# TensorE works on the identity until W lands, and ScalarE and VectorE take W's pieces and x in another order

## Chip, core and metric

One core of one Trainium2 chip. The time is device microseconds of one execution of the whole kernel; lower is better. The kernel before has a median of 739.07 us over 3 runs (739.04 to 739.59).

## What is computed

x has 128 batches of 64 rows and 1024 features, float32. Each batch has its own low-rank adapter, picked by an index:

```python
base_out = jnp.einsum('bti,oi->bto', x, W) + b
A = lora_As[adapter_mapping]
Bm = lora_Bs[adapter_mapping]
lora_h = jnp.einsum('bti,bir->btr', x, A)
lora_out = jnp.einsum('btr,bro->bto', lora_h, Bm)
return base_out + lora_out * SCALING
x = x + _L0_cond_ref(x, itok_B_0_23, ...)
```

W is 1024 x 1024, the adapters have rank 16, SCALING is 2.

## The kernel before, in words

The rows of x (8192) are cut into 64 tiles of 128, and two tiles make a pair, so there are 32 pairs. For each pair a 2 x 2 scheme of seven products (Strassen's, in Winograd's form) takes the place of eight: halves of x's pair of tiles and of its features against quarters of W and their sums. The products are called by their left and right operands: A11_B11, S1_T1, A12_B21, A22_T4, S2_T2, S4_B22, S3_T3. Every operand is split into a high part (float32r, a rounded copy) and a low part (the rest), and each product takes three matmuls for a step: high x high, high x low, low x high.

**The preparation**, which the change is about, runs once, on the program's five engines side by side:

- SP issues the loads: two quarters of W (into `W_lands`), pair 0 of x in eight blocks (`x_blk`, four for each tile, L248), the slots, the other two quarters of W (into `out_sb` and `held`, buffers that the main loop uses later, L276), then the adapters A and B of pair 0, and x and A of pair 1.
- POOL sets the constants (L324 to L338): ident (two instructions) and seven others; each raises `constants_set` by one. Later it takes pair 0's four sums of x (`x_sum_done`, L347), as soon as both tiles are turned, and then the low parts of six operands of x (L353).
- PE turns W's quarters into PSUM by matmuls against ident (`turn_W`, L768), in halves h = 0 and 1 of 8 matmuls each, and forms the sums T1, T2, T3, T4 by matmuls with minus_ident that take another operand off (`take_off`, L778: four matmuls for a half). Each half raises `W_set`. A take_off needs the other operand's high and low parts, so PE waits for their `W_lo_done` (`split`, L784).
- ACT copies each half from PSUM to its high part (`W_high`, L433; waits for `W_set`), the operands of x likewise (`x_high`, L374; waits for `x_turned_done` or `x_sum_done`), and A (`A_high`, L380 and L382).
- DVE subtracts: `W_low` (L626) for each half of W, `A_difference` (L492), `A_low` (L500); it transposes x's two tiles (`turn_x`, L471, one instruction for each tile) and prepares two rows of the bias in `B_split` (L635, L638).

Each engine works in program order, so the order in which the calls are written decides what waits behind what. `AT` numbers the 14 halves of W in the order in which PE makes them: A11_B11 (0, 1), S1_T1 (2, 3), S4_B22 (4, 5), then A12_B21 and S2_T2 in turn (6 to 9), then S3_T3 and A22_T4 in turn (10 to 13). The quarters B11, B12, B22, B21 land in this order.

**The main loop** (`windows`) goes through 32 windows, one for a pair, each with seven products and the small adapter matmuls on PE, while ACT and DVE copy out, sum, and prepare the next pair. Its first product (L672) waits for `W_lo_done` of S3_T3's first half, for x_lo of A11_B11 and for the first A_low (`operands_of`). DVE enters the main loop only when POOL has done all six x_lo of pair 0 (L653).

Of the kernel before, what the change touches and what calls it, by code (L numbers as in the profile page):

```python
# [12 lines left out]
P = 128  # L13
# [11 lines left out]
A11_B11, S1_T1, A12_B21, A22_T4, S2_T2, S4_B22, S3_T3 = range(7)  # L25
# [11 lines left out]
def cond_resid_lora(nc, x, slot_of_batch, W, bias, lora_As, lora_Bs, out):  # L37
    BATCHES, T, K = x.shape
    O = W.shape[0]
    SLOTS, _, R = lora_As.shape  # L40
    Q = 32
    NQ = P // Q
# [12 lines left out]
    C = OH // P  # L55
    BANK = 512
    CONSTANTS = 9
    PEELED = 2
    assert PER == 2 and RR == Q and OH == BANK and (PAIRS - 2 * PEELED) % 2 == 0

# [9 lines left out]
    with ExitStack() as ctx:  # L70
        def sb(name, shape, dt=F32):
            return ctx.enter_context(nc.sbuf_tensor(name, shape, dt))

        def sem(name):
            return ctx.enter_context(nc.semaphore(name))
# [26 lines left out]
        ident = sb("ident", [P, P])  # L102
# [4 lines left out]
        acc = ctx.enter_context(nc.psum_tensor("acc", [P, 8, BANK], F32))  # L107
# [31 lines left out]
        constants_set = sem("constants_set")  # L139
# [32 lines left out]
        def windows(eng, window):  # L172
            for p in range(PEELED):
                window(p, p % 2)
            with eng.Fori(PEELED // 2, (PAIRS - PEELED) // 2) as i:
                for b in range(2):
                    window(i * 2 + b, b)
            for p in range(PAIRS - PEELED, PAIRS):
                window(p, p % 2)
# [4 lines left out]
        def reused(p):  # L184

            return not isinstance(p, int) or p >= 1
# [23 lines left out]
        def right_hi(i, kt=slice(None)):  # L210
            if i in TA_OF:
                return TA_hi[:, TA_OF[i], kt, 0:OH]
            return TB_hi[:, TB_OF[i], kt]

        def x_source(i):
            return {
                A11_B11: x_turned[:, 0, 0:UH], A12_B21: x_turned[:, 0, UH:U],
                A22_T4: x_turned[:, 1, UH:U], S3_T3: x_turned[:, 1, 0:UH],
                S1_T1: x_sum[:, 0], S2_T2: x_sum[:, 1], S4_B22: x_sum[:, 2],
            }[i]  # L220
# [16 lines left out]
        def W_piece(i, h):  # L237
            bank = W_BANK[i] + 2 * h
            return acc[:, bank:bank + 2]
# [69 lines left out]
        def _(pool):  # L309
# [18 lines left out]
            for where, value in (  # L328
# [9 lines left out]
                pool.memset(where, value).then_inc(constants_set, 1)  # L338
            assert done[0] == CONSTANTS


            pool.wait_ge(constants_set, CONSTANTS)
            pool.wait_ge(x_turned_done, 2)
# [20 lines left out]
        def _(act):  # L364
            def x_high(i, p):
                if i in (A11_B11, A12_B21):
                    act.wait_ge(x_turned_done, p * 2 + 1)
                elif i == A22_T4:
                    act.wait_ge(x_turned_done, p * 2 + 2)
                else:  # L370
                    act.wait_ge(x_sum_done, p * 4 + {S1_T1: S1, S3_T3: S3, S2_T2: S2, S4_B22: S4}[i] + 1)
                if reused(p):
                    act.wait_ge(product_done, (p - 1) * PRODUCTS + i + 1)
                nc.scalar.activation(x_hi[:, i], x_source(i), ACT.Copy).then_inc(x_hi_done, 1)  # L374

            def A_high(p):
                act.wait_ge(A_loaded, (p + 1) * (16 * 2 * PER))
                if reused(p):
                    act.wait_ge(product_done, (p - 1) * PRODUCTS + A22_T4 + 1)
                nc.scalar.activation(A_columns(0, 0), A_of(0), ACT.Copy).then_inc(A_hi_done, 1)  # L380
                act.wait_ge(A_diff_done, p + 1)
                nc.scalar.activation(A_columns(1, 0), A_of(1), ACT.Copy).then_inc(A_hi_done, 1)  # L382
# [48 lines left out]
            def W_high(i, h):  # L431
                act.wait_ge(W_set, AT[i, h] + 1)
                nc.scalar.activation(right_hi(i, slice(2 * h, 2 * h + 2)), W_piece(i, h), ACT.Copy  # L433
                                     ).then_inc(W_hi_done, 1)

            for n in range(2):
                act.dma_start(B_raw[P - Q + n:P - Q + n + 1, 0, :], bias_dram).then_inc(bias_loaded, 16)
            act.wait_ge(constants_set, CONSTANTS)
            nc.scalar.activation(minus_ident[:, :], ident[:, :], ACT.Copy, scale=-1.0).then_inc(minus_done, 1)
# [3 lines left out]
            nc.scalar.activation(B_split[BIAS, 0], B_raw[BIAS, 0], ACT.Copy).then_inc(bias_done, 1)  # L443
            W_high(S1_T1, 0)
            W_high(S1_T1, 1)
            for i in (A11_B11, S1_T1, A12_B21, A22_T4):
                x_high(i, 0)
            W_high(S4_B22, 0)
            W_high(S4_B22, 1)
            W_high(A12_B21, 0)  # L450
            W_high(S2_T2, 0)
            W_high(A12_B21, 1)
            W_high(S2_T2, 1)
            A_high(0)
            x_high(S2_T2, 0)
            x_high(S4_B22, 0)
            W_high(S3_T3, 0)
            W_high(A22_T4, 0)
            W_high(S3_T3, 1)
            W_high(A22_T4, 1)  # L460
            windows(act, window)
    
        @block.vector
        def _(dve):
            def turn_x(p):
                for n in range(2):
                    dve.wait_ge(x_blk_loaded[n], (p + 1) * (16 * NQ))
                    if reused(p):
                        dve.wait_ge(x_hi_done, p * PRODUCTS)
                        dve.wait_ge(x_lo_done, p * PRODUCTS)  # L470
                    nc.vector.transpose(x_turned[:, n].rearrange("p u (r b) e -> p (u r) e b", r=NQ),  # L471
                                        x_blk[:, n].rearrange("p u r (a e) -> p (u r) e a", e=E)
                                        ).then_inc(x_turned_done, 1)
# [15 lines left out]
            def A_difference(p):  # L489
                dve.wait_ge(A_loaded, (p + 1) * (16 * 2 * PER))  # L490
                second = A_raw[:, 1, :, KH * R:KT * R]
                nc.vector.tensor_tensor(second, second, A_raw[:, 1, :, 0:KH * R], ALU.subtract  # L492
                                        ).then_inc(A_diff_done, 1)
# [129 lines left out]
            def W_low(i, h):  # L623
                dve.wait_ge(W_hi_done, AT[i, h] + 1)
                kt = slice(2 * h, 2 * h + 2)
                nc.vector.tensor_tensor(W_lo[:, i, kt], W_piece(i, h), right_hi(i, kt).bitcast(F32), ALU.subtract  # L626
                                        ).then_inc(W_lo_done, 1)

            W_low(A11_B11, 0)
            W_low(A11_B11, 1)  # L630
            W_low(S1_T1, 0)
            W_low(S1_T1, 1)
            turn_x(0)
            dve.wait_ge(bias_done, 1)
            nc.vector.scalar_tensor_tensor(B_split[BIAS, 1], B_split[BIAS, 0].bitcast(F32), bias_part[BIAS, 0:1],  # L635
                                           B_raw[BIAS, 0], ALU.mult, ALU.add).then_inc(bias_done, 1)
# [4 lines left out]
            W_low(S4_B22, 1)  # L641
            W_low(A12_B21, 0)
            W_low(S2_T2, 0)
            W_low(A12_B21, 1)
            A_difference(0)
            W_low(S2_T2, 1)
            A_low(0)
            W_low(S3_T3, 0)
# [8 lines left out]
        def _(pe):  # L657
# [105 lines left out]
            def turn_W(n, i, h):  # L763

                pe.wait_ge(W_loaded[n], 16)
                for kt in range(2 * h, 2 * h + 2):
                    for c in range(C):
                        last = pe.matmul(  # L768
                            acc[:, W_BANK[i] + kt, P * c:P * (c + 1)],
                            W_nat[n].rearrange("p c (u k e) -> p c u e k", u=UH, e=E)[:, c, kt // E, kt % E],  # L770
                            ident[:, :], start=c == 0, stop=True, skip_group_check=True)
                return last

            def take_off(i, other, h):

                for kt in range(2 * h, 2 * h + 2):
                    for part in (right_hi(other, kt), W_lo[:, other, kt]):
                        last = pe.matmul(acc[:, W_BANK[i] + kt], minus_ident[:, :], part, start=False, stop=True,  # L778
                                         skip_group_check=True)
                return last  # L780

            def split(i, h):

                pe.wait_ge(W_lo_done, AT[i, h] + 1)  # L784

            pe.wait_ge(constants_set, CONSTANTS)
            for h in range(2):
                turn_W(B11, A11_B11, h).then_inc(W_set, 1)
            for h in range(2):
                turn_W(B12, S1_T1, h)  # L790
                split(A11_B11, h)
                if h == 0:
                    pe.wait_ge(minus_done, 1)
                take_off(S1_T1, A11_B11, h).then_inc(W_set, 1)
            for h in range(2):
# [32 lines left out]
```

## Time and profile before

| | |
|---|---|
| median of 3 runs | 739.07 us (739.04 to 739.59) |
| the profiled execution | 739.53 us, its span 737.7 us |
| PE busy | 720.6 us (98%) |
| DVE busy | 583.6 us (79%) |
| ACT busy | 372.7 us (51%) |
| POOL busy | 107.9 us (15%) |
| first product starts | 40.39 us after the span's start |

Times within the span count from its start. A float32 matmul on ident shows as two records, so that the 24 matmuls that turn the first three halves stand as x48. A row of the timeline gives an instruction's start, its length, and in brackets the idle time of its engine before it, with what ended that. In rows the names L626 and so on are lines of the kernel before.

### The profile page before, as it was taken

What the parts mean: (1) busy time and instruction counts of PE and PEld (TensorE: products, weight loads), DVE (VectorE), ACT (ScalarE), POOL (GpSimd) and SP (SyncE); (2) the same over time, 40 slices, a digit from 0 to 9 for tenths busy, and PEclk for the clock granted to TensorE, in tenths of its full rate; (3) what the DMA queues carried; (4) which work ended last, traced back from release to release, by engine and by line L of the source; (5) the groups of instructions that cost most, each with busy time, mean ns of one, the idle gap of its engine ahead of it and who ended that gap; (6) DMA issues with size and microseconds to landing.
All of it is one profiled execution on the core that took longest, in us unless ns stands there. A gap on an engine that the chain in (4) does not pass through costs nothing.

```text
span 737.7 us, 18701 instructions
## 1 busy us (share of the span) xinstructions
PE 720.6 (98%) x5792; PEld 718.0 (97%) x5792; DVE 583.6 (79%) x971; ACT 372.7 (51%) x624; POOL 107.9 (15%) x148
## 2 busy tenths in 40 slices
PE   6699999999999999999999999999999999999997
PEld 6689999999999999999999999999999999999997
DVE  1798778877877887787788788788778778877874
ACT  3575444555544555554455555445555444555541
POOL 1611101111110111111011111011111101111110
PEclk9999999999999999999999999999999999999999
DMA  9335788997778898788889878878977787996754
GB/s 284 87 77 118 144 183 175 188 186 151 163 165 164 172 189 172 156 164 160 169 183 185 159 163 171 160 165 191 185 150 171 164 160 170 194 180 145 166 152 128
DMA packets 227817, 121.92 MB, mean 165 GB/s; under 512 B 206931, under 2 KB 207444, under 8 KB 227798
## 3 DMA queue, kind: packets, MB, share of 16 engines
q0 software_dynamic: 18000, 65.54, 39.4%
q1 hardware_dynamic: 209794, 56.13, 39.1%
q8 instruction: 10, 0.16, 0.1%
q14 instruction: 9, 0.07, 0.0%
q10 hardware_dynamic: 4, 0.01, 0.0%
HBM read 88.09 MB, written 33.55 MB: 165 GB/s over the span
## 4 chain that ended last, share of the span: by engine, by line
PE 96%; DVE 1%; DMA 1%; ACT 1%; POOL 0%; issue 0%; POOLq 0%
PE acc L672 31%; PE acc L679 30%; PE acc L676 29%; PE acc L708 4%; PE acc L768 2%; DMA W_lands<-in_L_cond_W 1%; DVE W_lo L626 1%; PE acc L778 1%; PE acc L759 0%; POOL x_sum L347 0%; DVE x_turned L471 0%; ACT TA_hi L433 0%; DVE TA_hi L500 0%; ACT x_hi L374 0%; ACT TB_hi L433 0%
## 5 line engine op out<-in xcount | busy, mean ns | idle before, releaser
L676 PE MATMUL acc<-W_lo,x_hi 128*128 128x256 f32 x1784 | 356.8, 282 | 0.0
L676 PEld LDWEIGHTS acc<-W_lo,x_hi 128*128 128x128 f32 x1784 | 295.4, 195 | 0.0
L672 PE MATMUL acc<-TA_hi,x_hi 128*128 128x256 f32 (+1 forms) x1024 | 219.7, 295 | 0.8 <-DVE W_lo L626 0.8
L679 PE MATMUL acc<-TA_hi,x_lo 128*128 128x256 f32 (+1 forms) x1024 | 213.2, 288 | 0.0
L395 ACT COPY held<-acc 128x512 f32<-128x512 f32 x127 | 74.6, 587 | 204.1 <-PE acc L679 204.1
L672 PEld LDWEIGHTS acc<-TA_hi,x_hi 128*128 128x128 f32 x1024 | 167.5, 195 | 1.2 <-DVE W_lo L626 1.2
L679 PEld LDWEIGHTS acc<-TA_hi,x_lo 128*128 128x128 f32 x1024 | 160.9, 196 | 0.0
L537 DVE TENSOR_TENSOR out_sb<-acc,held 128x512 f32<-128x512 f32 x126 | 86.8, 689 | 83.8 <-PE acc L708 43.9
L679 PE MATMUL acc<-TB_hi,x_lo 128*128 128x256 f32 x760 | 153.0, 283 | 0.0
L672 PE MATMUL acc<-TB_hi,x_hi 128*128 128x256 f32 x760 | 152.9, 282 | 0.0
L388 ACT ACTIVATE B_split<-B_raw 32x2048 fp32r<-32x2048 f32 x64 | 122.6, 1916 | 0.8
L672 PEld LDWEIGHTS acc<-TB_hi,x_hi 128*128 128x128 f32 x760 | 120.2, 195 | 0.0
L679 PEld LDWEIGHTS acc<-TB_hi,x_lo 128*128 128x128 f32 x760 | 119.7, 195 | 0.0
L374 ACT ACTIVATE x_hi<-x_sum 128x512 fp32r<-128x512 f32 x96 | 60.2, 628 | 78.8 <-PE acc L679 75.9
L318 POOL DMA_DIRECT2D out_sb<-in_x x62 | 55.6, 897 | 237.9 <-DVE out_sb L537 237.0
L320 POOL DMA_DIRECT2D out<-out_sb x62 | 34.2, 552 | 357.1 <-DMA out_sb<-in_x 350.9
L486 DVE TENSOR_TENSOR x_lo<-x_turned,x_hi 128x512 fp32r<-128x512 f32 x125 | 83.2, 686 | 1.0
L374 ACT ACTIVATE x_hi<-x_turned 128x512 fp32r<-128x512 f32 x128 | 81.1, 634 | 3.2 <-DVE x_turned L471 2.4
L471 DVE STREAM_TRANSPOSE x_turned<-x_blk 128x1024 f32<-128x1024 f32 x64 | 75.6, 1220 | 0.1
L507 DVE TENSOR_TENSOR B_split<-B_raw,B_split 32x2048 fp32r<-32x2048 f32 x32 | 73.0, 2281 | 2.6 <-ACT B_split L388 1.6
L486 DVE TENSOR_TENSOR x_lo<-x_sum,x_hi 128x512 fp32r<-128x512 f32 x93 | 63.6, 684 | 0.0
L401 ACT COPY h_parts<-acc 128x64 f32<-128x64 f32 x128 | 27.0, 211 | 52.1 <-PE acc L679 52.1
(64 smaller groups left out, 439.1 us busy)
## 6 DMA issues: line engine op xcount, KB each, us to landing
x_blk<-in_x SPq DMA_DIRECT2D x256, 128.0 KB, 6.0
out<-out_sb POOLq DMA_DIRECT2D x63, 512.0 KB, 4.0
out_sb<-in_x POOLq DMA_DIRECT2D x62, 512.0 KB, 6.1
A_raw<-in_L_cond_lora_As SPq DMA_DIRECT2D x128, 64.0 KB, 3.8
B_raw<-in_L_cond_lora_Bs SPq DMA_DIRECT2D x128, 64.0 KB, 2.1
W_lands<-in_L_cond_W SPq DMA_DIRECT2D x2, 1024.0 KB, 6.3
out_sb<-in_L_cond_W SPq DMA_DIRECT2D x1, 1024.0 KB, 5.5
held<-in_L_cond_W SPq DMA_DIRECT2D x1, 1024.0 KB, 7.9
```

The costliest lines, as they stand in the source:

```text
L318: pool.dma_start(out_sb[:, n], tile_of(x_tiles, p, n), accum_op=ALU.add).then_inc(added[n], 16)
L320: pool.dma_start(tile_of(out_tiles, p, n), out_sb[:, n]).then_inc(stored[n], 16)
L374: nc.scalar.activation(x_hi[:, i], x_source(i), ACT.Copy).then_inc(x_hi_done, 1)
L388: nc.scalar.activation(B_split[where:where + Q], B_raw[0:Q], ACT.Copy).then_inc(B_hi_done, 1)
L395: return nc.scalar.copy(held[:, HELD_OF[what]].rearrange("p (h o) -> p h o", h=2), slot(at)[:, :, 0:OQ])
L471: nc.vector.transpose(x_turned[:, n].rearrange("p u (r b) e -> p (u r) e b", r=NQ), x_blk[:, n].rearrange("p u r (a e) -> p (u r) e a", e= ...
L486: nc.vector.tensor_tensor(x_lo[:, i], x_source(i), x_hi[:, i].bitcast(F32), ALU.subtract).then_inc(x_lo_done, 1)
L507: nc.vector.tensor_tensor(B_split[Q:2 * Q], B_raw[0:Q], B_split[0:Q].bitcast(F32), ALU.subtract).then_inc(B_lo_done, 1)
L537: nc.vector.tensor_tensor(out_sb[:, n, first:first + OH].rearrange("p (h o) -> p h o", h=2), slot(at)[:, :, 0:OQ], held[:, HELD_OF[what]]. ...
L672: pe.matmul(acc[:, 2 * at + n, 0:OQ + n * h_columns], left(x_hi, i, kt), columns(i, kt, n, h_columns), start=first and kt == 0, stop=False ...
L676: pe.matmul(acc[:, 2 * at + n, 0:OQ], left(x_hi, i, kt), W_lo[:, i, kt, OQ * n:OQ * (n + 1)], start=False, stop=False, skip_group_check=no ...
L679: last = pe.matmul(acc[:, 2 * at + n, 0:OQ + n * h_columns // 2], left(x_lo, i, kt), columns(i, kt, n, h_columns // 2), start=False, stop= ...
```

## The change

PE waits only for ident (two of the nine constants) and then multiplies ident by ident 18 times into PSUM bank 7, which nothing reads; the wait for all constants moves to the first take_off. DVE turns x's first tile ahead of W_low of S1_T1's second half and the second tile behind it, where both stood behind; A_difference moves up by one place. ACT takes W_high of S4_B22 (B22) ahead of x_high of S1_T1, A12_B21 and A22_T4; of these, A22_T4 moves on behind S2_T2's first half, and x_high of S2_T2 and S4_B22 move behind all of W.

```diff
--- before.py
+++ after.py
@@ -55,6 +55,8 @@
     C = OH // P
     BANK = 512
     CONSTANTS = 9
+    IDENT_SET = 2
+    WARM_UP = 18
     PEELED = 2
     assert PER == 2 and RR == Q and OH == BANK and (PAIRS - 2 * PEELED) % 2 == 0
 
@@ -443,27 +445,29 @@
             nc.scalar.activation(B_split[BIAS, 0], B_raw[BIAS, 0], ACT.Copy).then_inc(bias_done, 1)
             W_high(S1_T1, 0)
             W_high(S1_T1, 1)
-            for i in (A11_B11, S1_T1, A12_B21, A22_T4):
-                x_high(i, 0)
+            x_high(A11_B11, 0)
             W_high(S4_B22, 0)
             W_high(S4_B22, 1)
+            x_high(S1_T1, 0)
+            x_high(A12_B21, 0)
             W_high(A12_B21, 0)
             W_high(S2_T2, 0)
+            x_high(A22_T4, 0)
             W_high(A12_B21, 1)
             W_high(S2_T2, 1)
             A_high(0)
-            x_high(S2_T2, 0)
-            x_high(S4_B22, 0)
             W_high(S3_T3, 0)
             W_high(A22_T4, 0)
             W_high(S3_T3, 1)
             W_high(A22_T4, 1)
+            x_high(S2_T2, 0)
+            x_high(S4_B22, 0)
             windows(act, window)
     
         @block.vector
         def _(dve):
-            def turn_x(p):
-                for n in range(2):
+            def turn_x(p, tiles=range(2)):
+                for n in tiles:
                     dve.wait_ge(x_blk_loaded[n], (p + 1) * (16 * NQ))
                     if reused(p):
                         dve.wait_ge(x_hi_done, p * PRODUCTS)
@@ -629,8 +633,9 @@
             W_low(A11_B11, 0)
             W_low(A11_B11, 1)
             W_low(S1_T1, 0)
+            turn_x(0, [0])
             W_low(S1_T1, 1)
-            turn_x(0)
+            turn_x(0, [1])
             dve.wait_ge(bias_done, 1)
             nc.vector.scalar_tensor_tensor(B_split[BIAS, 1], B_split[BIAS, 0].bitcast(F32), bias_part[BIAS, 0:1],
                                            B_raw[BIAS, 0], ALU.mult, ALU.add).then_inc(bias_done, 1)
@@ -641,8 +646,8 @@
             W_low(S4_B22, 1)
             W_low(A12_B21, 0)
             W_low(S2_T2, 0)
+            A_difference(0)
             W_low(A12_B21, 1)
-            A_difference(0)
             W_low(S2_T2, 1)
             A_low(0)
             W_low(S3_T3, 0)
@@ -783,13 +788,17 @@
 
                 pe.wait_ge(W_lo_done, AT[i, h] + 1)
 
-            pe.wait_ge(constants_set, CONSTANTS)
+
+            pe.wait_ge(constants_set, IDENT_SET)
+            for _ in range(WARM_UP):
+                pe.matmul(acc[:, 7, 0:P], ident[:, :], ident[:, :], start=True, stop=True)
             for h in range(2):
                 turn_W(B11, A11_B11, h).then_inc(W_set, 1)
             for h in range(2):
                 turn_W(B12, S1_T1, h)
                 split(A11_B11, h)
                 if h == 0:
+                    pe.wait_ge(constants_set, CONSTANTS)
                     pe.wait_ge(minus_done, 1)
                 take_off(S1_T1, A11_B11, h).then_inc(W_set, 1)
             for h in range(2):
```

On ACT, from the high parts of S1_T1 on, before (TA_hi and TB_hi are high parts of W, x_hi those of x; TB_hi x2 are the two halves of S4_B22):

```order
L433 ACTIVATE TA_hi<-acc 128x2x512 x2
L374 ACTIVATE x_hi<-x_turned 128x512
L374 ACTIVATE x_hi<-x_sum 128x512
L374 ACTIVATE x_hi<-x_turned 128x512 x2
L433 ACTIVATE TB_hi<-acc 128x1024 x2
L433 ACTIVATE TA_hi<-acc 128x2x512
```

and now:

```order
L435 ACTIVATE TA_hi<-acc 128x2x512 x2
L376 ACTIVATE x_hi<-x_turned 128x512
L435 ACTIVATE TB_hi<-acc 128x1024 x2
L376 ACTIVATE x_hi<-x_sum 128x512
L376 ACTIVATE x_hi<-x_turned 128x512
L435 ACTIVATE TA_hi<-acc 128x2x512
L435 ACTIVATE TB_hi<-acc 128x1024
L376 ACTIVATE x_hi<-x_turned 128x512
```

The first x_hi that reads x_sum (S1_T1) stood ahead of B22's two halves and now stands behind them.

On DVE, from the start to the second half of S2_T2, before (W_lo are low parts of W):

```order
L626 TENSOR_TENSOR W_lo<-acc,TA_hi 128x1024 x4
L471 STREAM_TRANSPOSE x_turned<-x_blk 128x16x2x32 x2
L635 SCALAR_TENSOR_TENSOR B_split<-B_split,bias_part,B_raw 2x1024
L638 TENSOR_SCALAR B_split<-B_split 2x1024
L626 TENSOR_TENSOR W_lo<-acc,TB_hi 128x1024 x2
L626 TENSOR_TENSOR W_lo<-acc,TA_hi 128x1024
L626 TENSOR_TENSOR W_lo<-acc,TB_hi 128x1024
L626 TENSOR_TENSOR W_lo<-acc,TA_hi 128x1024
L492 TENSOR_TENSOR A_raw<-A_raw 128x2x64
L626 TENSOR_TENSOR W_lo<-acc,TB_hi 128x1024
```

and now:

```order
L630 TENSOR_TENSOR W_lo<-acc,TA_hi 128x1024 x3
L475 STREAM_TRANSPOSE x_turned<-x_blk 128x16x2x32
L630 TENSOR_TENSOR W_lo<-acc,TA_hi 128x1024
L475 STREAM_TRANSPOSE x_turned<-x_blk 128x16x2x32
L640 SCALAR_TENSOR_TENSOR B_split<-B_split,bias_part,B_raw 2x1024
L643 TENSOR_SCALAR B_split<-B_split 2x1024
L630 TENSOR_TENSOR W_lo<-acc,TB_hi 128x1024 x2
L630 TENSOR_TENSOR W_lo<-acc,TA_hi 128x1024
L630 TENSOR_TENSOR W_lo<-acc,TB_hi 128x1024
L496 TENSOR_TENSOR A_raw<-A_raw 128x2x64
L630 TENSOR_TENSOR W_lo<-acc,TA_hi 128x1024
L630 TENSOR_TENSOR W_lo<-acc,TB_hi 128x1024
```

The first tile's transpose went in front of the fourth W_lo; the bias rows (L640, L643) still stand between the second tile and B22's W_lo.

## Rows read from the trace of the kernel before

**Rows 1.** Busy time by stage, main loop: stretch, length, busy us (x instructions) per engine, clock, DMA

```profile
40.40:720.00 679.60, 679.60 (x5521) 679.60 (x5522) 555.10 (x936) 351.78 (x598) 88.86 (x123) 1.00 0.80 166
```

**Rows 2.** Timeline of TensorE: start us, us, engine line operation out<-in xcount [idle before <-releaser]

```profile
6.00 8.56 PE L768 MATMUL acc<-ident,W_lands 128*128 128x128 f32 x48 [6.00 <-DMA W_lands<-in_L_cond_W]
...
17.13 0.48 PE L778 MATMUL acc<-TA_hi,minus_ident 128*128 128x512 f32 x1
...
18.14 3.92 PE L768 MATMUL acc<-ident,out_sb 128*128 128x128 f32 x32
21.90 2.05 PE L768 MATMUL acc<-ident,held 128*128 128x128 f32 x16
29.26 0.79 PE L778 MATMUL acc<-TA_hi,minus_ident 128*128 128x512 f32 x1 [5.31 <-DVE W_lo L626]
...
31.13 2.64 PE L768 MATMUL acc<-ident,held 128*128 128x128 f32 x16
...
40.39 0.54 PE L672 MATMUL acc<-TA_hi,x_hi 128*128 128x256 f32 x2 [0.79 <-DVE W_lo L626]
```

**Rows 3.** TensorE by stretch: length, busy us (x records), granted clock, DMA share, GB/s

```profile
6.00:12.00 6.00, 6.00 (x28) 1.00 1.25 277
29.20:32.40 3.20, 3.14 (x10) 0.50 0.77 175
733.00:734.00 1.00, 0.65 (x6) 1.00 0.97 397
735.00:736.00 1.00, 0.00 (x0) 0.80 0.50 170
```

**Rows 4.** Timeline of ACT in the preparation

```profile
18.34 1.02 ACT L433 ACTIVATE TA_hi<-acc 128x1024 fp32r<-128x1024 f32 x1 [1.78 <-PE acc L778]
...
25.37 0.63 ACT L374 ACTIVATE x_hi<-x_sum 128x512 fp32r<-128x512 f32 x1 [2.93 <-POOL x_sum L347]
...
33.80 1.03 ACT L433 ACTIVATE TA_hi<-acc 128x1024 fp32r<-128x1024 f32 x1 [1.41 <-PE acc L768]
```

**Rows 5.** Timeline of DVE, preparation and first window

```profile
19.39 1.23 DVE L626 TENSOR_TENSOR W_lo<-acc,TA_hi 128x1024 fp32r<-128x1024 f32 x1 [1.58 <-ACT TA_hi L433]
20.53 2.36 DVE L471 STREAM_TRANSPOSE x_turned<-x_blk 128x1024 f32<-128x1024 f32 x2
...
24.25 1.64 DVE L638 TENSOR_SCALAR B_split<-B_split 2x1024 fp32r<-2x1024 f32 x1
27.98 2.36 DVE L626 TENSOR_TENSOR W_lo<-acc,TB_hi 128x1024 fp32r<-128x1024 f32 x2 [2.09 <-ACT TB_hi L433]
...
37.34 1.85 DVE L500 TENSOR_TENSOR TA_hi<-A_raw,TA_hi 128x256 fp32r<-128x256 f32 x2
39.12 1.21 DVE L626 TENSOR_TENSOR W_lo<-acc,TB_hi 128x1024 fp32r<-128x1024 f32 x1
...
43.65 0.68 DVE L486 TENSOR_TENSOR x_lo<-x_turned,x_hi 128x512 fp32r<-128x512 f32 x1
...
53.10 0.81 DVE L515 TENSOR_REDUCE h_rows<-h_parts 64x32 f32<-64x128 f32 x2 [0.97 <-ACT h_parts L401]
...
58.51 0.75 DVE L500 TENSOR_TENSOR TA_hi<-A_raw,TA_hi 128x256 fp32r<-128x256 f32 x2
```

**Rows 6.** Timeline of POOL in the preparation

```profile
1.18 0.29 POOL L326 TENSOR_SCALAR_AFFINE_SELECT ident<-ident 128x128 f32<-128x128 f32 x1 [0.24 <-POOL ident L324]
...
37.40 2.94 POOL L353 TENSOR_TENSOR x_lo<-x_sum,x_hi 128x512 fp32r<-128x512 f32 x2 [2.26 <-ACT x_hi L374]
```

**Rows 7.** Timeline of SP, the queue that issues the loads

```profile
1.79 8.67 SPq L248 DMA_DIRECT2D x_blk<-in_x  x8
...
11.08 0.39 SPq L276 DMA_DIRECT2D out_sb<-in_L_cond_W  x1
```

**Rows 8.** DMA issues of the page: out<-in, count, KB each, median us to landing

```profile
out_sb<-in_L_cond_W SPq DMA_DIRECT2D x1, 1024.0 KB, 5.5
```

**Rows 9.** The x_blk tile up to 12 us, its eight loads

```profile
DMA to landing us min/median/max: 3.8/5.8/7.7
```

## Prediction

> **What bounds the kernel now.** I read the busy time by stage first. From 40.40 us to 720 us TensorE is busy for 679.60 of 679.60 us [rows 1]: the main loop is bound by TensorE alone, and nothing in the diff touches it. So the change is worth what it takes off the time before the first product, which starts at 40.39 [rows 2]. TensorE's timeline comes next: before 40.39 it waits 5.31 us ahead of the take-off matmuls of S2's first half, released by a W_lo of DVE [rows 2]. ACT's and DVE's timelines follow that wait back [rows 4, 5]. B22's transposes end near 21.9 [rows 2], but DVE only gets to B22's low part at 27.98, having waited 2.09 us for ACT's high part [rows 5]; and ACT stood 2.93 us in front of x_hi of S1, waiting for POOL's first sum, with B22's high parts queued behind it [rows 4]. TensorE's pace is read by counting records: 28 in the 6.00 us from 6.00 [rows 3], 0.214 us each, against 32 from 18.14 to 21.90 [rows 2], 0.1175 each. That is 1.2 GHz and then 2.4 GHz, although the clock column says 1.00 for the first stretch. After the 5.31 us wait the granted clock was 0.50 for 3.2 us [rows 3], and four take-off matmuls took 1.87 us (29.26 to 31.13) where they take 1.01 (17.13 to 18.14) [rows 2].
>
> **The warm-up.** 18 matmuls are 36 records. ident is set at 1.18 + 0.29 = 1.47 [rows 6], so they start near 1.6, some 4.4 us before W's first transpose does today [rows 2]. The cost before the clock rises is bounded by the two rises of the trace: 6.0 us of work before the first, 3.2 us before the second [rows 3]. I take 4.6 us, the middle, since the two are equally near. Then 4.6 / 0.214 = 21.5 records run slowly, 14.5 at 0.1175 take 1.7 us, and W's first transpose starts at 7.9, not 6.00. With 3.2 us it would be 7.27, with 6.0 us 8.54. The filler thus overruns W's landing by about 2 us, and has to earn this back. From there all runs at 2.4 GHz: 64 records x 0.1175 = 7.52 and eight take-offs 2 x 1.01, so B22's transposes start at 17.44 against 18.14 [rows 2]. **Gain so far 0.7 us** (1.33 to 0.06). B22 is there: issued at 11.08 [rows 7], 5.5 us to landing [rows 8].
>
> The Trainium skill ("TensorE: Matmul & The Clock Gate", Part 1) says that the point at which the clock rises is tied to time and not to a number of matmuls, and shifts from run to run against the kernel's start. By it the runs would spread over the three cases above, 733.3 to 734.5; if 28 slow records were a fixed price, as in this one trace, each run would give 734.5. The 0.55 us between the three times of before speak for the page.
>
> **x's tiles between W's pieces (DVE).** The take-offs of S1's halves start at 17.44 - 1.01 = 16.43 and, 16 records and 1.01 earlier, 13.54. ACT follows 1.21 later (17.13 to 18.34 [rows 2, 4]) and DVE 1.05 after ACT (18.34 to 19.39 [rows 4, 5]): W_lo of S1's first half at 15.80, and behind it, 1.14 later [rows 5], x's first tile at 16.94, for 1.18 (two take 2.36 [rows 5]). S1's second half is ready at 16.43 + 1.21 + 1.05 = 18.69, so the tile fits into a wait and costs nothing. Were x late, that W_lo would be; but the last x block is issued by 1.79 + 8.67 = 10.46 [rows 7] and lands at most 7.7 later [rows 9], at 18.2, before the second tile's turn at 18.69 + 1.14 = 19.83; the first tile's blocks are the four ahead of it. From the start of the second tile's transpose to the end of the bias rows the trace has 24.25 + 1.64 - 20.53 - 1.18 = 4.18 [rows 5]: DVE is free at 24.01.
>
> **B22 ahead of x's sums (ACT).** B22's halves are turned by 17.44 + 2 x 1.88 = 21.2, and ACT now takes them before it waits for POOL's sum, about 1.02 each [rows 4], done by 22.5. So ACT no longer decides; DVE's bias rows do. W_lo of B22 starts at 24.01 against 27.98 and the take-offs of S2 1.28 later (27.98 to 29.26 [rows 5, 2]), at **25.29 against 29.26**. TensorE's wait in front of them shrinks from 5.31 us to some 2, and I take it that the clock stays up.
>
> **The rest of the chain.** Take-offs 1.01, 16 transposes 2.05 [rows 2]: A12_B21's second half is turned at 28.35 (33.80 before [rows 4]). ACT 28.38, DVE 1.05 later at 29.43. A_difference now stands ahead of this W_lo, where DVE waits anyway, so S2's second half follows at 30.57; its take-offs end before ACT is free for it. A_low starts at 31.71 and takes until S3's W_lo the 1.78 us of the trace (37.34 to 39.12 [rows 5]): 33.49. TensorE follows 1.27 later (39.12 to 40.39 [rows 5, 2]): first product at **34.76, which is 5.63 us earlier**. A_low is the term I know least: 1.85 us for two with POOL busy beside it [rows 5, 6], 0.75 in the main loop [rows 5]. Its place changes from x_lo of S2 to x_lo of A12 and A22 on POOL. Bounds: 1.1 less, or, if each of the two waited for a whole POOL instruction of 1.47 (2.94 for two [rows 6]), 3.7 and so 1.9 more. I keep 1.85, since POOL is as busy there: its four sums and six x_lo follow x's second tile, as before.
>
> **What is late next.** x_hi of S2 and S4 now come behind all of W on ACT: near 35.0 and 35.6. POOL's two x_lo (2.94 us [rows 6]) end near 38.5, and only then does DVE enter the main loop, 3.8 us behind TensorE's start against 43.65 - 40.39 = 3.26 before [rows 5, 2]. DVE then waits 0.97 us for h_parts in the first window [rows 5], which covers the 0.5. S2's product itself starts four products later, at 3.03 us each (679.6 us for 32 windows of 7 products [rows 1]), near 46.9. On SP the loads of B and of x's next tiles are released earlier, with the bias rows and the transposes; none is on the path. The later wait for all constants costs nothing: ACT's minus_ident is done before.
>
> **Sum.** The profiled execution took 739.53 us (span 737.72): 739.53 - 5.63 = **733.9 us**. The median of the runs, 739.07, is 0.46 below the profiled one; the clock's phase is in both, so I do not subtract that as well. A difference under 0.2% (1.5 us) is about what a measurement of this kernel cannot tell from no change.
>
> **Rivals.**
> 1. *The clock falls in the new wait.* The gap of some 2 us stays. For: at the end of the span the granted clock fell between 735 and 736 (mean 0.80 [rows 3]), about 2 us after the last product, which ended near 733.65 [rows 3]. Against: after B21's first half at 23.95 it fell only behind the 5.31 us wait. Price: take-offs 1.87 for 1.01, transposes 2.67 (31.13 to 33.80 [rows 2, 4]) for 2.08: 1.45 us, so 735.35. Chance 0.22.
> 2. *The filler does not lift the clock.* It multiplies an identity, mostly zeros, and the trace shows no such work. Then it runs to 1.6 + 36 x 0.214 = 9.3, W's turning starts as slowly as before, 3.3 us later, and B22's transposes start at 21.44, 4.0 later than in my sum: 737.9, no difference that can be told from the median. Against: the gate saw W's transposes, the same instruction with the same ident. Chance 0.05.
> 3. *Slower: the clock falls and does not come back before the main loop.* After the 2 us wait the preparation goes on with short waits, each time with TensorE idle. If these hold it at 1.2 GHz, the eight take-offs on the way to S3 cost 8 x 0.215 = 1.7 more on top of the 1.45, and each product at that clock costs 3.03 more (twice the time of one). With one product the gain of 5.63 is gone; with two it is 739.53 - 5.63 + 3.15 + 6.06 = 743.1. Against: after the one fall of the trace the clock was back within 3.2 us [rows 3]. Chance 0.03.
>
> **How the numbers follow.** The forecast has 0.70; its own range is 732.8 to 735.8, from the bounds of A_low and of the clock's rise. The two low bounds together give 733.9 - 1.1 - 0.6 = 732.2; rival 1 with the late rise gives 735.35 + 0.64 = 736.0. The range is 732.1 to 736.2, and leaves out rivals 2 and 3 and some corners of the first two. Forecast and rival 1 are faster, 0.92; rival 2 is the same, 0.05; rival 3 slower, 0.03.
>
> **What would show it.** TensorE's timeline should have 36 records of ident on ident from about 1.6, their pace doubling after 3 to 6 us, W's first transpose at 7.3 to 8.5 and B22's at 17.4. ACT should have no wait for POOL ahead of B22's high parts; DVE should go from the bias rows straight into B22's W_lo near 24; the wait of TensorE there should be near 2 us with the clock at 1.00 behind it; and the first product should start near 34.8, with a busy main loop behind it. I am wrong if the clock column shows 0.50 after 24, if DVE waits for ACT at B22, or if A_low takes 3 us.

## The result, and the profile after

The changed kernel has a median of 733.38 us (733.03 to 733.72, 4 runs) against 739.16 us (739.04 to 739.59, 4 runs) beside it: ratio 0.9919, interval 0.9906 to 0.9932. That is 5.8 us less; 733.9 was forecast, in a range of 732.1 to 736.2. The profiled execution took 733.03 us, span 731.2 us.

TensorE's timeline of the changed kernel, to be held against [rows 2]; columns as there:

```profile
1.52 5.71 PE L794 MATMUL acc<-ident 128*128 128x128 f32 x36 [1.52 <-POOL ident L328]
7.07 5.82 PE L773 MATMUL acc<-ident,W_lands 128*128 128x128 f32 x48
...
15.45 0.48 PE L783 MATMUL acc<-TA_hi,minus_ident 128*128 128x512 f32 x1
...
17.51 4.04 PE L773 MATMUL acc<-ident,out_sb 128*128 128x128 f32 x32 [0.89 <-DMA out_sb<-in_L_cond_W]
21.39 2.05 PE L773 MATMUL acc<-ident,held 128*128 128x128 f32 x16
24.41 0.50 PE L783 MATMUL acc<-TA_hi,minus_ident 128*128 128x512 f32 x1 [0.97 <-DVE W_lo L630]
...
25.44 2.04 PE L773 MATMUL acc<-ident,held 128*128 128x128 f32 x16
...
33.98 0.54 PE L677 MATMUL acc<-TA_hi,x_hi 128*128 128x256 f32 x2 [0.88 <-DVE W_lo L630]
```

The filler's 36 records start at 1.52, W's first transpose at 7.07 (6.00 before, 7.9 forecast), B22's at 17.51 (18.14, forecast 17.44). TensorE had been free for B22 0.89 us earlier and waited for its landing, which the forecast had taken as done by 16.6. The wait ahead of S2's take-offs is 0.97 us in place of 5.31, the take-offs start at 24.41 (29.26, forecast 25.29) and the first product at 33.98: **6.41 us earlier** than the 40.39 of before, where 5.63 had been forecast.

The same kernel by stretch (length, TensorE's busy time and records, granted clock, DMA):

```profile
1.50:4.50 3.00, 2.98 (x14) 1.00 0.89 257
4.60:7.07 2.47, 2.47 (x25) 1.00 1.05 396
24.00:33.90 9.90, 7.94 (x40) 1.00 0.47 107
34.00:725.00 691.00, 691.00 (x5616) 1.00 0.79 165
```

14 records fit into the first 3.00 us (0.214 us each, 1.2 GHz) and 25 into the 2.47 us behind (2.4 GHz): the clock rose after some 3 us of filler. From 24 to the first product it stays at 1.00, where the kernel before had 0.50 [rows 3], and the main loop is busy throughout, 691.00 of 691.00 us, as in [rows 1].

ACT's timeline, against [rows 4]:

```profile
16.66 1.02 ACT L435 ACTIVATE TA_hi<-acc 128x1024 fp32r<-128x1024 f32 x1 [1.78 <-PE acc L783]
...
19.70 1.03 ACT L435 ACTIVATE TB_hi<-acc 128x1024 fp32r<-128x1024 f32 x1 [1.37 <-PE acc L773]
21.59 1.02 ACT L435 ACTIVATE TB_hi<-acc 128x1024 fp32r<-128x1024 f32 x1 [0.86 <-PE acc L773]
22.57 0.63 ACT L376 ACTIVATE x_hi<-x_sum 128x512 fp32r<-128x512 f32 x1
...
27.52 1.03 ACT L435 ACTIVATE TA_hi<-acc 128x1024 fp32r<-128x1024 f32 x1 [0.33 <-PE acc L773]
```

B22's two high parts (19.70, 21.59) now wait for TensorE only, and x_hi of S1 behind them (22.57) no longer waits: POOL's sum is there. DVE's timeline, against [rows 5]:

```profile
17.71 1.23 DVE L630 TENSOR_TENSOR W_lo<-acc,TA_hi 128x1024 fp32r<-128x1024 f32 x1 [0.42 <-ACT TA_hi L435]
18.85 1.24 DVE L475 STREAM_TRANSPOSE x_turned<-x_blk 128x1024 f32<-128x1024 f32 x1
...
21.44 1.65 DVE L643 TENSOR_SCALAR B_split<-B_split 2x1024 fp32r<-2x1024 f32 x1
23.13 2.35 DVE L630 TENSOR_TENSOR W_lo<-acc,TB_hi 128x1024 fp32r<-128x1024 f32 x2
...
30.85 1.94 DVE L504 TENSOR_TENSOR TA_hi<-A_raw,TA_hi 128x256 fp32r<-128x256 f32 x2
32.71 1.21 DVE L630 TENSOR_TENSOR W_lo<-acc,TB_hi 128x1024 fp32r<-128x1024 f32 x1
```

x's second tile stands behind the fourth W_lo, the bias rows end at 23.09, and B22's W_lo starts at 23.13 without a wait: VectorE's bias rows set this point, as forecast (24.01). A_low takes 1.94 us (1.85 forecast) with POOL at work beside it:

```profile
29.79 2.71 POOL L355 TENSOR_TENSOR x_lo<-x_turned,x_hi 128x512 fp32r<-128x512 f32 x2
```

### The profile page after: what moved, and what is told of

Same layout as the page of the kernel before. It is cut to its first block, busy times and chain, and to the rows that moved or that the text cites. A ratio compares the mean times of both kernels' runs of the same rounds, so it can differ in the third digit from the quotient of the medians.

```text
span 731.2 us, 18772 instructions
## 1 busy us (share of the span) xinstructions
PE 722.1 (99%) x5828; PEld 719.3 (98%) x5828; DVE 584.1 (80%) x971; ACT 373.0 (51%) x624; POOL 107.6 (15%) x148
## 4 chain that ended last, share of the span: by engine, by line
PE 97%; DVE 2%; ACT 0%; issue 0%; POOL 0%; POOLq 0%
PE acc L677 31%; PE acc L684 30%; PE acc L681 29%; PE acc L713 4%; PE acc L773 1%; PE acc L794 1%; DVE W_lo L630 1%; PE acc L783 0%; PE acc L764 0%; ACT TA_hi L435 0%; DVE TA_hi L504 0%; DVE B_split L643 0%; DVE B_split L640 0%; DVE x_turned L475 0%; DVE out_sb L600 0%
```

## The experiments

Three chips were used, and the kernel before has medians of 739.6 to 739.9 on them; so each kernel stands beside the runs of before on its own chip.

| run | median us (runs) | before there | ratio and interval | first product in its trace | from W_lo to it |
|---|---|---|---|---|---|
| e1_filler_only | 739.16 (11) | 739.71 | 0.9996 (0.9987 to 1.0005) | 38.78 | 21.09 |
| e2_no_filler | 734.12 (5) | 739.71 | 0.9923 (0.9909 to 0.9936) | 35.22 | 16.26 |
| e3_act_order_only | 736.79 (6) | 739.71 | 0.9964 (0.9952 to 0.9977) | 36.96 | 17.74 |
| e4_x_turn_only | 739.52 (11) | 739.71 | 0.9993 (0.9984 to 1.0002) | 39.42 | 20.76 |
| after_again | 734.08 (5) | 739.89 | 0.9921 (0.9908 to 0.9935) | 34.71 | 16.75 |
| e5_clock_kept | 737.52 (7) | 739.89 | 0.9976 (0.9965 to 0.9988) | 38.43 | 20.07 |
| e10_filler_and_kept | 738.09 (11) | 739.89 | 0.9977 (0.9968 to 0.9986) | 38.12 | 20.04 |
| e6_filler_12 | 732.65 (4) | 739.89 | 0.9908 (0.9893 to 0.9923) | 33.37 | 16.68 |
| after_third | 734.20 (5) | 739.63 | 0.9926 (0.9912 to 0.9939) | 34.79 | 16.77 |
| no_filler_again | 734.27 (5) | 739.63 | 0.9925 (0.9912 to 0.9939) | 35.53 | 16.26 |
| e9_bias_first_filler_12 | 731.94 (4) | 739.63 | 0.9897 (0.9882 to 0.9912) | 32.25 | 14.92 |
| e11_bias_first_clock_kept | 731.50 (4) | 739.63 | 0.9887 (0.9872 to 0.9902) | 33.01 | 15.17 |

The last two columns are of the profiled execution alone. Its own time less the first product's start is nearly constant: 739.53 - 40.39 = 699.14 before, 733.03 - 33.98 = 699.05 after, and between 698.9 and 699.6 in all others but e4 (740.06 - 39.42 = 700.64). So the first product's start is the whole of the change's effect; what e4 adds is told below.

The last column is the span from the start of W_lo of S1_T1's second half to the first product. The filler, and the moment at which the clock rises, move the start of this span; the two orders, and a later fall of the clock, move its length. It is 40.39 - 19.39 = 21.00 us before [rows 2, 5] and 33.98 - 17.71 = 16.27 after, where the forecast had 34.76 - 18.69 = 16.07. In e2 and no_filler_again, which have both orders and no filler, it is 16.26 in each: **the two orders take off 4.7 us** while the clock stays up, with the filler and without it. In the two traces of the change in which the clock falls, it is 16.75 and 16.77.

**The parts alone.** The filler without the orders:

```diff
-            pe.wait_ge(constants_set, CONSTANTS)
+            pe.wait_ge(constants_set, IDENT_SET)
+            for _ in range(WARM_UP):
+                pe.matmul(acc[:, 7, 0:P], ident[:, :], ident[:, :], start=True, stop=True)
...
```

> The kernel before with the 18 matmuls on ident alone; ScalarE's and VectorE's orders as before. Theory (the filler is worth what W's turning gains, and the rest of the preparation follows it one for one): in the trace of the change the high part of S1_T1's second half starts at 16.66 against 18.34, 1.7 us earlier, so the first product comes at 38.7 and the time is 1.2 to 1.7 us under the kernel before, 737.4 to 737.9; TensorE's wait ahead of S2's take-offs stays near 4 us and the granted clock falls to 0.50 in or behind it. Rival (the filler only moves the slow stretch: it overruns W's landing and gives nothing back): 739, first product at 40.0 or later.

In the trace the first product is at 38.78, where theory had 38.7, and that run took 737.94 us. But that is the fastest of the 11 runs, which go to 740.28; their median, 739.16, is the rival's 739 and does not differ from before within the interval. TensorE's timeline, and the stretch with the clock:

```profile
27.57 0.50 PE L780 MATMUL acc<-TA_hi,minus_ident 128*128 128x512 f32 x1 [3.84 <-DVE W_lo L628]
...
28.78 3.38 PE L770 MATMUL acc<-ident,held 128*128 128x128 f32 x16
...
38.78 0.54 PE L674 MATMUL acc<-TA_hi,x_hi 128*128 128x256 f32 x2 [0.79 <-DVE W_lo L628]
```

```profile
28.40:31.70 3.30, 3.30 (x16) 0.50 0.89 188
```

TensorE waits 3.84 us ahead of the take-offs, the clock falls 0.8 us behind this wait, and B21's second half (16 records) takes 3.38 us where it takes 2.04 at 2.4 GHz. Theory held for the one trace and failed for the median.

The orders without the filler:

```diff
-    WARM_UP = 18
+    WARM_UP = 0
```

> The change without its 18 matmuls (none instead). Theory (the two orders are most of the gain, and do not need the filler): W is turned as before, the low part of S1_T1's second half starts at 19.39, and from there to the first product the 16.27 us of the change's trace: 35.7, 4.7 us before the kernel before; 734.4 to 734.9, 1.0 to 1.7 us over the change. The clock stays at 1.00 from 12 us on. Rival (the filler is most of it): 737 or more.

734.12, where 734.4 to 734.9 was expected: the two orders carry nearly all of the gain. VectorE's W_lo of S1_T1's second half, TensorE's wait and its first product:

```profile
18.96 1.23 DVE L630 TENSOR_TENSOR W_lo<-acc,TA_hi 128x1024 fp32r<-128x1024 f32 x1 [0.43 <-ACT TA_hi L435]
...
25.65 0.50 PE L783 MATMUL acc<-TA_hi,minus_ident 128*128 128x512 f32 x1 [2.14 <-DVE W_lo L630]
...
35.22 0.54 PE L677 MATMUL acc<-TA_hi,x_hi 128*128 128x256 f32 x2 [0.88 <-DVE W_lo L630]
```

The wait is 2.14 us, and the clock was still at 1.00 from 26 us to 35 us. Run again beside the change on one chip:

> The changed kernel once more, to stand beside the next one on one chip. Theory: 733.0 where the clock stays up, 734.3 where it falls in the wait of 1.0 to 1.8 us ahead of S2's take-offs (as in one trace so far); median 733.4 to 734.1.

> The change without the 18 matmuls, on the same chip as the change. Theory now (the two orders carry the gain; 18 matmuls overrun W's landing and give back what they earn): within 0.4 us of the change. The prediction had 0.7 us between them, 1.3 at most.

734.20 (733.81 to 734.65) and 734.27 (733.73 to 734.66): the medians of the two differ by 0.07 us, which is no difference. Five runs each, spread over 0.8 and 0.9 us, do not show that the 18 matmuls are worth exactly nothing; over all chips the median is 733.86 for the 14 runs of the change and 734.24 for the 10 without the matmuls. In the two traces the first product is at 34.79 and 35.53, but the one is the fastest of its five runs and the other the second slowest.

Each order alone:

```diff
+            x_high(A11_B11, 0)
+            W_high(S4_B22, 0)
+            W_high(S4_B22, 1)
+            x_high(S1_T1, 0)
...
```

> The kernel before with ScalarE's new order alone. Theory (ScalarE's wait for POOL's sum ahead of B22 was the costly one; then VectorE's bias rows are the bound): W_lo of B22 right behind the bias rows at 25.9 and not at 27.98, take-offs of S2 near 27.2, first product near 36.8: 3.5 us under the kernel before, 735.5; the clock may stay up, as TensorE's wait is then 3.2 us and not 5.3. If the clock still falls: 737. Rival (x's operands are then late for the first product or POOL): no gain.

736.79, between the two cases of theory (735.5 with the clock up, 737 with it down). B22's W_lo starts right behind the bias rows, as expected:

```profile
25.75 2.36 DVE L628 TENSOR_TENSOR W_lo<-acc,TB_hi 128x1024 fp32r<-128x1024 f32 x2
```

In this trace TensorE waited 3.26 us ahead of S2's take-offs and the clock fell at 28.5.

```diff
             W_low(S1_T1, 0)
+            turn_x(0, [0])
             W_low(S1_T1, 1)
-            turn_x(0)
+            turn_x(0, [1])
```

(A_difference is moved as in the change, too.)

> The kernel before with VectorE's new order alone (x's tiles between the low parts of S1_T1, A_difference one place earlier). Theory: both tiles are turned 1.14 us earlier, and POOL's sum, x_hi of S1, B22's high part and all behind follow: 1.1 to 1.3 us under the kernel before, 737.8 to 738.0; TensorE's wait near 4.2 us, with the granted clock at 0.50 behind it. Rival (the tile delays the low part of S1_T1's second half, and with it W): no gain or 0.5 us slower.

No gain in the median, and a spread from 737.99 to 740.41. The trace shows two losses. The take-offs of S2 start 1.85 us earlier than before (27.41 against 29.26; 0.73 of this is W_lo of S1_T1's second half at 18.66 and not 19.39, as the clock rose earlier), but the two A_low take 2.89 us where they took 1.85, with POOL's low parts of the sums beside them:

```profile
35.34 2.89 DVE L500 TENSOR_TENSOR TA_hi<-A_raw,TA_hi 128x256 fp32r<-128x256 f32 x2
...
35.23 2.72 POOL L353 TENSOR_TENSOR x_lo<-x_sum,x_hi 128x512 fp32r<-128x512 f32 x2 [1.93 <-ACT x_hi L374]
```

And the 1 us that the first product still came earlier (39.42 against 40.39) did not arrive. TensorE by stretch, of this kernel:

```profile
27.40:30.70 3.30, 3.29 (x11) 0.50 0.86 190
30.80:39.40 8.60, 6.08 (x30) 1.00 0.06 14
39.42:40.90 1.48, 1.48 (x11) 1.00 0.60 97
41.00:44.30 3.30, 3.30 (x17) 0.50 0.22 35
```

The clock fell twice: at the end of the 4.19 us wait, and once more at 41 us, inside the main loop, after a stretch in which TensorE was busy 6.08 of 8.60 us, the last 1.81 us ahead of the first product idle. 17 records in 3.30 us stand against 11 in the 1.48 us just before: at that pace they take 2.3. So about 1.0 us is lost in the rows shown, the larger part of the 1.5 by which 700.64 exceeds 699.14. It is close to the third rival, in another kernel than the one forecast: the clock did come back, but it fell again in the main loop.

**The clock by itself.** If the fall is a cost of its own, filling the wait must give it back:

```diff
                 turn_W(B21, A12_B21, h).then_inc(W_set, 1)
+                if h == 0:
+                    split(S1_T1, 1)
+                    for _ in range(18):
+                        pe.matmul(acc[:, 7, 0:P], ident[:, :], ident[:, :], start=True, stop=True)
                 split(S4_B22, h)
```

> The kernel before with 18 matmuls of ident on ident put into TensorE's 5.3 us wait ahead of S2's first take-offs (into a PSUM bank that is read by then); nothing else is changed. Theory (the fall of the clock in that wait is a cost of its own, here and where the filler or one order was tried alone): clock at 1.00 from its first rise to the end of the products, the four take-offs in 1.0 us and not 1.87, first product 1.45 us earlier; 1.4 to 2 us under the kernel before, and a narrower spread. Rival (ScalarE and VectorE set the pace there whatever the clock): no gain.

737.52 against 739.89, ratio 0.9976: 2.4 us by the medians (1.8 by the ratio, 0.9 to 2.6 by its interval), with no other change. The first product of the trace, at 38.43, is 1.96 us earlier than before, but 1.03 of this is W_lo of S1_T1's second half at 18.36 and not 19.39, ahead of the filled wait; from there to the first product the trace has 20.07 us for 21.00, so the fall costs about 0.9 us. In the trace the clock stays up through the filled wait and behind it:

```profile
22.75:27.50 4.75, 4.18 (x38) 1.00 0.32 85
28.20:31.10 2.90, 2.87 (x21) 1.00 0.96 216
```

The spread did not narrow as a whole: five of the seven runs lie within 737.29 to 737.63, the others at 738.32 and 739.53. With the filler ahead of W as well (`WARM_UP`, and 14 in place of 18 in the wait):

> The filler alone (old orders), and 14 more matmuls of ident on ident in TensorE's wait of 3.8 us ahead of S2's take-offs. Theory (the filler's 1.7 us earlier start of the first product was lost to the clock, which fell in that wait): clock at 1.00 throughout, first product near 37.4, 736.0 to 736.6, so 2.5 to 3 us under the filler alone. Rival (the filler alone gains nothing for another reason, in the main loop): the same 739 as the filler alone.

Missed: 738.09, not 736.0 to 736.6. The clock is at 1.00 throughout the trace, but the first product is at 38.12, not 37.4, and the ratio is that of the filled wait without the filler (0.9977 and 0.9976). Six of the 11 runs have a mean granted clock below 1.000, so the clock was not held up in all; but the five at 1.000 lie at 737.27 to 738.09, and the five of e5 at 1.000 lie at 737.29 to 737.63. So the filler alone did not only lose to the clock: with the clock up, 18 matmuls are still worth nothing that shows.

**The change again, and its own wait.**

> The changed kernel as it is, beside the others on one chip. Theory: 733.4, with no fall of the granted clock between its rise and the end of the products; against the version without the 18 matmuls (734.12 on its chip) the filler is then worth about 0.7 us. Rival: the filler is worth nothing once the orders are changed, 734.1.

734.08 (733.03 to 734.33), the rival's number. In this trace the first rival came true. TensorE by stretch:

```profile
22.90:24.60 1.70, 0.00 (x0) 1.00 0.44 116
25.60:28.90 3.30, 3.30 (x17) 0.50 0.86 195
```

A wait of 1.76 us lies behind B21's first half, and the clock falls within a microsecond of its end. The first product came at 34.71, which is 0.73 later than in the trace with the clock up, and not the 1.45 forecast for the fall. Up to A_low the fall costs about what was forecast (32.61 against 30.85, of which 0.24 is there before the fall, so 1.5), but A_low, now later, found POOL done and took 0.75 us in place of 1.94:

```profile
32.61 0.75 DVE L504 TENSOR_TENSOR TA_hi<-A_raw,TA_hi 128x256 fp32r<-128x256 f32 x2
```

The change's third trace (after_third) is alike: wait 2.11, clock at 0.50 from 25.7 us, A_low 0.75, first product 34.79. The 14 runs of the change fall into three groups by their mean granted clock: 1.000 in three (733.03 to 733.13), 0.998 in four (733.62 to 733.81; the two traces with the fall are among these), 0.999 in seven (733.91 to 734.65). No run of the last group was traced, and its 0.999 does not mean the same fall: the traces of e2 and no_filler_again have 0.999 as well, with the clock at 1.00 in the preparation and low only behind the last product. What makes these seven runs the slowest stays open. A late rise of the clock, for which the prediction's own sum gives 734.5, would fit their times.

**Better versions.** Twelve matmuls for eighteen:

```diff
-    WARM_UP = 18
+    WARM_UP = 12
```

> The change with 12 matmuls on ident and not 18. Theory (18 overrun W's landing: W's first transpose starts at 7.07, and W is there at 5.9): W's first transpose starts near 6.0 where the clock rises early, so W's chain is up to 1.1 us earlier, and 0.7 to 1.0 us of this reach the first product; 732.4 to 732.8. Rival (the clock rises later with less filler, or B22's landing, for which TensorE waited 0.89 us, sets the pace): 733.4 as before.

732.65 (732.31 to 733.59), as expected, and 1.4 under the change's median on the same chip (733.03 to 734.33):

```profile
1.52 4.68 PE L794 MATMUL acc<-ident 128*128 128x128 f32 x24 [1.52 <-POOL ident L328]
6.04 5.82 PE L773 MATMUL acc<-ident,W_lands 128*128 128x128 f32 x48
...
17.65 5.56 PE L773 MATMUL acc<-ident,out_sb 128*128 128x128 f32 x32 [2.06 <-DMA out_sb<-in_L_cond_W]
```

```profile
18.90:22.20 3.30, 3.30 (x17) 0.50 0.49 97
```

W's first transpose is at 6.04, just behind its landing. TensorE then waits 2.06 us for B22, and the clock falls 1.2 us behind this wait; even so the first product is at 33.37. That is 1.34 before the trace of the change on the same chip, in which the clock fell too and W's first transpose came 1.27 later. Against the trace with the clock up (33.98) only 0.61 is left, and there A_low makes it: it starts later than in that trace (31.27 against 30.85), but takes 0.75 us and not 1.94. Next the bias rows, which set the start of B22's W_lo, go where ScalarE and VectorE are idle:

```diff
+            act.wait_ge(bias_loaded, 32)
+            nc.scalar.activation(B_split[BIAS, 0], B_raw[BIAS, 0], ACT.Copy).then_inc(bias_done, 1)
             W_high(A11_B11, 0)
             W_high(A11_B11, 1)
-            act.wait_ge(bias_loaded, 32)
-            nc.scalar.activation(B_split[BIAS, 0], B_raw[BIAS, 0], ACT.Copy).then_inc(bias_done, 1)
...
+            dve.wait_ge(bias_done, 1)
...
             W_low(A11_B11, 0)
```

> The change with 12 matmuls on ident, and the bias rows moved on ScalarE and VectorE ahead of W's first piece, where both engines wait. Theory (the bias rows, 3.0 us on VectorE between x's second tile and B22, set the start of S2's take-offs): these start as soon as TensorE is done with B21's first half, without a wait; POOL's first sums no longer share with the bias rows and end 2 us earlier, so that the two A_low find POOL idle (0.75 us and not 1.9): first product near 31.6 to 32.6, 731.0 to 732.0, against 732.65 with 12 matmuls alone. Rival (TensorE's turning of W is the bound by then): 732.5.

731.94 (731.17 to 732.63). VectorE's and TensorE's timelines:

```profile
7.50 0.69 DVE L637 TENSOR_SCALAR B_split<-B_split 2x1024 fp32r<-2x1024 f32 x1
...
20.30 1.22 DVE L630 TENSOR_TENSOR W_lo<-acc,TB_hi 128x1024 fp32r<-128x1024 f32 x1 [0.59 <-ACT TB_hi L435]
...
29.14 1.92 DVE L504 TENSOR_TENSOR TA_hi<-A_raw,TA_hi 128x256 fp32r<-128x256 f32 x2
```

```profile
22.72 0.48 PE L783 MATMUL acc<-TA_hi,minus_ident 128*128 128x512 f32 x1
...
32.25 0.54 PE L677 MATMUL acc<-TA_hi,x_hi 128*128 128x256 f32 x2 [0.86 <-DVE W_lo L630]
```

The bias rows are done at 8.19, B22's W_lo waits for ACT and TensorE instead, and TensorE goes from B21's first half into the take-offs (22.72) without a wait. The second bias row takes 0.69 us here and took 1.65 in the change, and POOL's first sum, which ran beside the bias rows there, takes 1.27 and took 2.29. One part missed: A_low still takes 1.92 us, as POOL's x_lo have moved up with everything else. Against e6, on another chip, the intervals of the ratios overlap, so that the worth of this step by itself rests on the trace (14.92 us from W_lo to the first product, 16.68 in e6). Then the wait for B22 filled:

```diff
+            for _ in range(8):
+                pe.matmul(acc[:, 0, 0:P], ident[:, :], ident[:, :], start=True, stop=True)
             for h in range(2):
                 turn_W(B22, S4_B22, h).then_inc(W_set, 1)
```

> The same and 8 more matmuls on ident in TensorE's 2 us wait for B22 to land. Theory: with 12 matmuls the clock can fall in that wait (it did in the one trace, 18.8 to 22.3 us, and B22's 32 records took 5.4 us and not 3.8); with the wait filled it does not, the spread is narrower and the median 0.3 to 1 us lower than with the bias rows and 12 alone. Rival: the fillers delay B22's transposes and nothing is gained.

731.50 (731.07 to 732.49) against 731.94: the intervals of the two overlap and the spread is hardly narrower (1.42 us, 1.46 in e9), so this last step is not shown. Two of e9's four runs have a mean clock of 0.997 (732.57 and 732.63), and no run of e11 is below 0.999; but the rival shows too, as B22's transposes start at 18.36 in its trace, right behind the filler, and at 17.05 in that of e9. Both are faster than the change on the same chip (734.20) by 2.3 and 2.7 us, and about 8 us under the kernel before.

## Why the prediction was right, and where not

- **The bound.** Right: the main loop did not change, and the time moved with the first product's start (699.0 to 699.1 us from there, before and after). VectorE entered the main loop 3.60 us behind the first product (37.58), near the 3.8 forecast, at no cost that shows.
- **x's tiles and B22 ahead of the sums.** Right in mechanism, and near in size: 4.7 us in the traces (21.00 to 16.26), where 4.9 was forecast (5.63 - 0.7). By medians the version without the filler is 5.4 and 5.6 us under the kernel before; part of the rest lies in where W's chain starts, which shifts from run to run (18.96 and 19.27, before 19.39). B22's W_lo follows the bias rows directly, as the working said. Alone, ScalarE's order is worth 2.9 us and VectorE's nothing that shows: the one leaves TensorE a wait of 3.26 us and the other 4.19, the clock falls in or behind each, and only both bring the wait down to about 2.
- **"Gain so far 0.7 us", the warm-up.** This term was too large for the median: beside the version without the 18 matmuls the change is 0.07 us faster, and with the clock up (e5, e10) nothing shows either. It is not nothing in every run. W_lo of S1_T1's second half starts at 17.69 to 18.08 in the five traces with the 18 matmuls and at 18.36 to 19.39 in the six without; the runs of the change at a mean clock of 1.000 (733.0 to 733.1) are 0.6 us and more under every run without the filler (733.73 to 734.66), while its seven at 0.999 are no faster than these. The prediction's own bounds, 1.33 to 0.06, cover this. Part of the loss is seen: 18 overrun W's landing (W starts at 7.07 to 7.37, with 12 at 6.04), and behind them TensorE waits for B22 or for VectorE. In the change's traces the clock fell in two of three, in those without filler in neither of two. Whether the filler brings that about or only meets it by chance, five traces do not tell; it stays open.
- **"I take it that the clock stays up."** It did in one trace of the change and fell in two, where the prediction's own sign of being wrong (0.50 after 24 us) came. The price forecast for the fall, 1.45, was about right up to A_low and 0.7 to 0.8 by the first product, because A_low then runs without POOL.
- **TensorE's remaining wait** ahead of S2's take-offs was 0.97 to 2.14 us in the five traces with both orders and 18 matmuls or none, near the "some 2" forecast; the 0.97 is one in which TensorE had waited 0.89 for B22 earlier. "B22 is there" missed by that much, at no cost, since the bias rows were the later.
- **The second rival**, a filler that does not lift the clock, did not come: from 4.6 us on the filler's records take 0.1 us each. **The third**, a clock that is down in the main loop, did not show in the three traces of the change; the second stretch at 1.2 GHz in e4 shows that it can happen.
- **The rise of the clock.** In the eight traces with filler ahead of W it came 2.9 to 6.1 us after the filler's start, so after 14 to 29 records at 0.214 us; in the six without, 3.3 to 6.0 us after W's first transpose. That the point is tied to time and not to a number of matmuls, and shifts from run to run, is what the prediction took from the Trainium skill ("TensorE: Matmul & The Clock Gate", Part 1). The traces agree that it is no fixed number of records and that it shifts; the runs of the change spread over 733.03 to 734.65, where 733.3 to 734.5 was given by that reading, though the falls of the clock have a part in this spread.

In the profiled execution the first product is 0.78 us earlier than forecast, and the step that makes this is the clock's rise: after 3.0 us of filler and not 4.6, so that W's first transpose comes 0.83 earlier; the steps behind it on the path, from the take-offs of S1 to the first product, are then as forecast to 0.2 us. For the medians (733.38, 734.08 and 734.20) the nearness to 733.9 is in part luck, as single runs of the change differ by 1.6 us, and which of them come more often was not known.

## What to carry to other kernels

A wait of TensorE costs more than its length when the clock falls in or behind it, here about 0.9 us (e5), so a partial edit that leaves a long wait can show little; judge the parts together, or fill the wait and see. Filler that warms the engine should end when the data land: here 12 matmuls did better than 18, which queued ahead of the work. Work without a deadline, such as the bias rows here, is better placed in the first idle stretch of its engine than in front of what the bottleneck waits for. Where single runs differ by more than the part that is being judged, compare a span within the traces that the part alone can move, and not only the medians.

## What had not been expected of the hardware

The clock fell behind waits as short as 1.76 us (after_again) and 2.06 us (e6), 0.9 and 1.2 us after their end, and held through waits of 2.14 us (e2) and 2.13 us (no_filler_again) ahead of the same take-offs; the changed kernel met both, a fall and none, in different runs. And B22, 1 MB, issued at 11.0 to 11.1, took 6.3 us to land in one trace of the change, so that TensorE had it only at 17.5, and 5.5 and 5.6 us in the two others; in e1, e6 and e10 it took 6.5 to 6.7.
